# A two-layer graph network on one core: the start of the kernel put into a hand-written order on four engines

### What is the reference?

```python
def _L0(x, adj, alpha, W, b):
    A = adj * alpha[0] + eye(N)
    d = power(A.sum(axis=2), -0.5)
    norm_A = d[:, :, None] * A * d[:, None, :]
    h = einsum('bij,bjf->bif', norm_A, x)
    return relu(einsum('bnf,of->bno', h, W) + b)

def _L1(x, adj, mask, weight, w_ih, w_hh, b_ih, b_hh):
    A = (adj != 0)
    h = x
    for l in range(5):
        m = einsum('bnd,de->bne', h, weight[l])
        agg = einsum('bij,bid->bjd', A, m)
        gi, gh = agg @ w_ih.T + b_ih, h @ w_hh.T + b_hh
        r = sigmoid(gi_r + gh_r)
        z = sigmoid(gi_z + gh_z)
        n = tanh(gi_n + r * gh_n)
        h = (1 - z) * n + z * h
    return h * mask[..., None]

x = _layernorm(x + _L0(x, adj, alpha, W, b))
x = _layernorm(x + _L1(x, adj, nodemask, weight, w_ih, w_hh, b_ih, b_hh))
```

### What does the change do?

On PE, ACT, DVE and POOL the preparation and steps 0 and 1 are taken out of the loop, which now starts at slot 2, and are written out call by call. The repeated bodies become small functions with the same operations and waits. Octets 1 to 3 are handled in halves A (graphs 0 to 3) and B (graphs 4 to 7) in an interleaved order. `degree(4)` and `root_of_degree(4)`, before in slot 1, are part of the list. ACT begins with a sigmoid of one column into a tile that nothing reads. The loop from slot 2 on has the operations that it had, in their order. The waits of the new functions are those of the old lines.

```diff
 PE
             turn_top()
-            turn_adj(1, HALVES)
+            turn_adj(1, A)
+            convolve(1, A)
+            turn_adj(1, B)
+            linear(1, A)
+            convolve(1, B)
             turn_weights()
-            convolve(1, HALVES)
-            linear(1, HALVES)
+            turn_adj(2, A)
+            linear(1, B)
+            convolve(2, A)
+            turn_adj(2, B)
             pe.wait_ge(turned_set, 3)
             aggregate(0)
             message_weights()
-            turn_adj(2, HALVES)
-
-            for n in range(LAST_SLOT + 1):
...
+            convolve(2, B)
+            linear(2, A)
+
+            pe.wait_ge(msg_lo_set, LAYERS)
+            r_of_state(0)
+            linear(2, B)
+            turn_adj(3, A)
+            r_of_messages(0)
+            aggregate(1)
+            n_of_state(0)
+            convolve(3, A)
+            z_products(0)
+            turn_adj(3, B)
+            n_of_messages(0)
+            linear(3, A)
+
+            r_of_state(1)
+            convolve(3, B)
+            r_of_messages(1)
+            linear(3, B)
+            n_of_state(1)
+            aggregate(2)
+            z_products(1)
+            n_of_messages(1)
+
+            for n in range(2, LAST_SLOT + 1):
 ACT
+            act.wait_ge(consts_set, 5)
+            nc.scalar.activation(unused[:], one[:, 0:1], ACT.Sigmoid)
             take_conv(0, HALVES)
-            for b, e in HALVES:
-                normed(norms[0], norm_sems[0], 0, b, e).then_inc(x1_done, 1)
-                first_hi(0, ((b, e),))
             take_conv(1, HALVES)
+            half_norm(0, 0)
+            first_hi(0, A)
             turn_weights()
+            half_norm(0, 1)
+            first_hi(0, B)
+            take_conv(2, A)
             agg_hi_part(0)
             message_weights()
-            first_norm(1)
+            half_norm(1, 0)
+            take_conv(2, B)
+            half_norm(1, 1)
             first_hi(1, HALVES)
...
+            r_sigmoid(0)
+            agg_hi_part(1)
+            half_norm(2, 0)
+            take_conv(3, A)
+            z_sigmoid(0)
+            half_norm(2, 1)
+            first_hi(2, HALVES)
+            scale_first_state(0)
+            candidate(0)
+
+            take_conv(3, B)
+            r_sigmoid(1)
+            agg_hi_part(2)
+            half_norm(3, 0)
+            z_sigmoid(1)
+            half_norm(3, 1)
+            first_hi(3, HALVES)
 DVE
             degree(0, HALVES)
-            add_loops(0, HALVES)
+            pattern(0)
+            add_loops(0, A)
             misc()
-            pattern(0)
+            add_loops(0, B)
+            degree(1, HALVES)
             weight_bounds()
-            for b, e in HALVES:
-                residual(0, b, e)
-                first_sum(0, b, e)
-                first_statistics(0, b, e)
+            first_sums(0, 0)
+            first_sums(0, 1)
+            add_loops(1, A)
             scale_weights()
-            degree(1, HALVES)
-            add_loops(1, HALVES)
-            first_lo(0, HALVES)
+            add_loops(1, B)
+            half_statistics(0, 0)
+            half_statistics(0, 1)
+            first_sums(1, 0)
+            pattern(1)
+            degree(2, HALVES)
             state_weights()
-            pattern(1)
...
+            first_lo(0, A)
+            add_loops(2, A)
+            first_sums(1, 1)
+            first_lo(0, B)
+            half_statistics(1, 0)
+            add_loops(2, B)
+            half_statistics(1, 1)
             agg_lo_part(0)
             message_weights()
...
+            first_sums(2, 0)
+            degree(3, HALVES)
+            first_lo(1, HALVES)
+            first_sums(2, 1)
+            add_loops(3, A)
+            half_statistics(2, 0)
+            dve.wait_ge(bias_hn_set, 1)
+
+            agg_lo_part(1)
+            reset_of(0)
+            half_statistics(2, 1)
             pattern(2)
-            dve.wait_ge(bias_hn_set, 1)
+            pattern(3)
+            add_loops(3, B)
+            candidate(0)
+
+            first_sums(3, 0)
+            first_lo(2, A)
+            half_statistics(3, 0)
+            first_lo(2, B)
+            first_sums(3, 1)
+            half_statistics(3, 1)
+            degree(4, WHOLE)
+            reset_of(1)
+            agg_lo_part(2)
+            candidate(1)
+            next_state(0)
 POOL
+            root_of_degree(1, *A)
+            root_of_degree(1, *B)
+            spread(1, *A)
+            spread(1, *B)
+            half_scale(0, 0)
+            half_scale(0, 1)
+            root_of_degree(2, *A)
+            spread(2, *A)
+            root_of_degree(2, *B)
+            spread(2, *B)
+            half_scale(1, 0)
+            half_scale(1, 1)
+            root_of_degree(3, *A)
+            spread(3, *A)
+            root_of_degree(3, *B)
+            first_state(0)
+            spread(3, *B)
+            half_scale(2, 0)
+            half_scale(2, 1)
+            first_state(1)
+            update(0)
+            half_scale(3, 0)
+            half_scale(3, 1)
+            root_of_degree(4, 0, BATCH)
```

More of the change, by code:

```diff
@@ L130, in resnorm_graph_kernel @@
         minus_one = sb("minus_one", [P, BATCH])
+        unused = sb("unused", [P, 1])
         one = sb("one", [P, BATCH])
@@ L446, in aggregate, with weights_of, state_of, msgs_of @@
                 last.then_inc(agg_mm, 1)
+            def weights_of(n):
+                w_state = [(w_hh_hi[:, cols(i)], w_hh_lo[:, cols(i)]) for i in range(GATES)]
+                w_msgs = [(msg_hi[:, layer_of(n), cols(i)], msg_lo[:, layer_of(n), cols(i)]) for i in range(GATES)]
+                return w_state, w_msgs
+            def state_of(n):
+                return half[:, n % OCTETS, 0, :], half[:, n % OCTETS, 1, :]
+            def msgs_of(n):
+                return agg_hi[:, n % 2, :], agg_lo[:, n % 2, :]
+            def r_of_state(n):
+                if is_first_layer(n):
+                    pe.wait_ge(half0_in[n % 2], 16 * turned_back(n))
+                else:
+                    wait(pe, half_hi_done, pairs(n))
+                    wait(pe, half_lo_done, pairs(n))
+                wait(pe, z_done, n)
+                product(ps_rz, weights_of(n)[0][0], state_of(n), True, False)
+            def r_of_messages(n):
+                wait(pe, agg_hi_done, n + 1)
+                wait(pe, agg_lo_done, n + 1)
+                product(ps_rz, weights_of(n)[1][0], msgs_of(n), False, True).then_inc(r_mm, 1)
+            def n_of_state(n):
+                wait(pe, cand_done, n)
+                product(ps_n, weights_of(n)[0][2], state_of(n), True, True).then_inc(hn_mm, 1)
+            def z_products(n):
+                wait(pe, r_done, n + 1)
+                product(ps_rz, weights_of(n)[0][1], state_of(n), True, False)
+                product(ps_rz, weights_of(n)[1][1], msgs_of(n), False, True).then_inc(z_mm, 1)
+            def n_of_messages(n):
+                wait(pe, rh_done, n + 1)
+                product(ps_n, weights_of(n)[1][2], msgs_of(n), True, True).then_inc(in_mm, 1)
+            A, B = HALVES[:1], HALVES[1:]
             pe.wait_ge(ident_set, 2)
@@ L461, in _ @@
             message_weights()
-            turn_adj(2, HALVES)
-            for n in range(LAST_SLOT + 1):
-                if is_step(n):
[L466 to L489, removed]
+            convolve(2, B)
[21 more added lines that the diff above has]
+            for n in range(2, LAST_SLOT + 1):
+                if is_step(n):
+                    r_of_state(n)
+                    r_of_messages(n)
+                    n_of_state(n)
                 if is_step(n + 1):
@@ L494, in _ @@
                 if is_step(n):
[L495 to L502, removed]
+                    z_products(n)
+                    n_of_messages(n)
                 for o in hT_at(n):
@@ L588, in first_hi, with scale_first_state, candidate, r_sigmoid @@
                                          scale=MESSAGE_SCALE).then_inc(nat0_hi_done, (e - b) // QUAD)
+            def scale_first_state(s):
+                wait(act, h0_sum_done, octet_of(s) + 1)
+                nc.scalar.activation(h_of(s), h_of(s), ACT.Copy, scale=1.0 / MESSAGE_SCALE).then_inc(h0_done, 1)
+            def candidate(s):
+                wait(act, cand_done, s + 1)
+                wait(act, h_done, s - 1)
+                nc.scalar.activation(n_gate[:, s % 2, :], cand[:], ACT.Tanh, bias=biasT[:, 2:3],
+                                     scale=unscale[:, 2:3]).then_inc(n_done, 1)
+            def r_sigmoid(n):
+                wait(act, r_mm, n + 1)
+                wait(act, rh_done, n)
+                nc.scalar.activation(r_gate[:], ps_rz[:], ACT.Sigmoid, bias=bias_rz[:, 0:1],
+                                     scale=unscale[:, 0:1]).then_inc(r_done, 1)
+            def z_sigmoid(n):
+                wait(act, z_mm, n + 1)
+                wait(act, zdiff_done, n - 1)
+                nc.scalar.activation(z_gate[:, n % 2, :], ps_rz[:], ACT.Sigmoid, bias=bias_rz[:, 1:2],
```

(117 more changed lines are left out.)

### What does the profiler show before the change?

The page is one execution under the profiler, slowest core; times in us unless marked ns, Lnnn a source line. Parts: engine busy times, 40 slices in busy tenths (PEclk is TensorE's granted clock), DMA queues, the critical chain, the costliest instruction groups (busy, mean ns, idle before and its releaser), DMA issues. The chain is left out here.

```text
span 894.9 us, 13585 instructions
## 1 busy us (share of the span) xinstructions
PE 817.1 (91%) x4953; PEld 455.9 (51%) x4953; DVE 739.1 (83%) x888; ACT 577.5 (65%) x705; POOL 628.5 (70%) x448
## 2 busy tenths in 40 slices
PE   5778899999999899999999899999999889999970
PEld 4545455555555455555555455645555444444440
DVE  5775689898889989898889989898989977877763
ACT  2454666666758785766658875766667876566635
POOL 4457776776858986865859996866759975556564
PEclk9697899999999999999999999999999999999985
DMA  9211443253234364343224264443313244233303
GB/s 229 72 24 24 72 93 86 57 109 57 48 68 74 64 157 102 81 96 70 48 52 91 52 156 104 90 96 59 59 37 59 48 104 109 48 71 58 61 0 94
DMA packets 218462, 68.91 MB, mean 77 GB/s; under 512 B 167446, under 2 KB 218396, under 8 KB 218396
## 3 DMA queue, kind: packets, MB, share of 16 engines
q1 hardware_dynamic: 216352, 67.12, 36.1%
q10 hardware_dynamic: 2044, 0.92, 0.4%
HBM read 17.70 MB, written 8.39 MB: 29 GB/s over the span
## 5 line engine op out<-in xcount | busy, mean ns | idle before, releaser
L946 POOL TENSOR_TENSOR diff<-h,n_gate 128x1024 f32<-128x1024 f32 x80 | 195.5, 2444 | 182.9 <-ACT n_gate L611 180.0
L949 POOL TENSOR_TENSOR diff<-diff,z_gate 128x1024 f32<-128x1024 f32 x80 | 212.5, 2656 | 6.3
L834 DVE SCALAR_TENSOR_TENSOR cand<-ps_n,bias_hn,r_gate 128x1024 f32<-128x1024 f32 x80 | 102.5, 1282 | 82.4 <-PE ps_n L390 61.4
L611 ACT ACTIVATE n_gate<-cand,miscT,unscale 128x1024 f32<-128x1024 f32 x80 | 99.2, 1240 | 104.2 <-DVE cand L862 104.2
L840 DVE SCALAR_TENSOR_TENSOR half<-h,half 128x1024 f16<-128x1024 f32 x64 | 147.1, 2298 | 0.0
L640 ACT ACTIVATE z_gate<-ps_rz,bias_rz,unscale 128x1024 f32<-128x1024 f32 x80 | 96.2, 1203 | 76.0 <-PE ps_rz L390 58.8
L549 ACT ACTIVATE x<-x,shift,rstd 128x128 f32<-128x128 f32 x256 | 107.0, 485 | 24.5 <-POOL shift L923 24.5
L620 ACT ACTIVATE r_gate<-ps_rz,bias_rz,unscale 128x1024 f32<-128x1024 f32 x80 | 96.0, 1200 | 40.7 <-PE ps_rz L390 39.9
L862 DVE TENSOR_TENSOR cand<-ps_n,cand 128x1024 f32<-128x1024 f32 x80 | 97.2, 1215 | 28.4 <-PE ps_n L390 28.3
L386 PE MATMUL ps_rz<-half,w_hh_lo 128*128 128x512 f16 x320 | 95.6, 380 | 18.0 <-ACT z_gate L640 12.2
L867 DVE TENSOR_TENSOR h<-n_gate,diff 128x1024 f32<-128x1024 f32 x80 | 105.1, 1313 | 6.2 <-POOL diff L949 6.2
(11 more groups left out here) (108 smaller groups left out, 1367.4 us busy)
## 6 DMA issues: line engine op xcount, KB each, us to landing
out_dram<-x SPq DMA_DIRECT2D x16, 512.0 KB, 4.0
adj_raw<-in_adj_dram SPq DMA_DIRECT2D x15, 512.0 KB, 4.9
x<-in_x_dram SPq DMA_DIRECT2D x15, 512.0 KB, 5.6
nat<-half SPq DMA_TRANSPOSE x64, 4.2
adj_raw<-in_adj_dram SPq DMA_DIRECT2D x2, 256.0 KB, 4.7
x<-in_x_dram SPq DMA_DIRECT2D x2, 256.0 KB, 5.9
weight_in<-in_L_gnn_weight_dram ACTq DMA_DIRECT2D x1, 320.0 KB, 6.4
half<-nat SPq DMA_TRANSPOSE x16, 4.3
```

What stands on the lines that cost most here:

```text
L611: nc.scalar.activation(n_gate[:, (n - 1) % 2, :], cand[:], ACT.Tanh, bias=biasT[:, 2:3], scale=unscale[:, 2:3]).then_inc(n_done, 1)
L834: nc.vector.scalar_tensor_tensor(cand[:], ps_n[:], bias_hn[:], r_gate[:], ALU.add, ALU.mult)\
L946: nc.gpsimd.tensor_tensor(diff[:], h_of(s), n_gate[:, s % 2, :], ALU.subtract).then_inc(diff_done, 1)
L949: nc.gpsimd.tensor_tensor(diff[:], diff[:], z_gate[:, s % 2, :], ALU.mult).then_inc(zdiff_done, 1)
```

### How long did it take before?

| | |
|---|---|
| time, median of 3 runs | 894.56 us (894.04 to 896.14) |
| the profiled execution's own time | 896.7 us |
| its span in the trace | 894.9 us |
| PE busy | 817.1 us (91%) |
| DVE busy | 739.1 us (83%) |
| POOL busy | 628.5 us (70%) |
| ACT busy | 577.5 us (65%) |

### Faster or slower?

Run time went down by 1.7%.

The changed kernel takes 880.06 us, the median of 4 runs (878.71 to 881.84); the kernel before took 895.35 us in the same comparison (4 runs). The ratio is 0.9825, with a 95% interval of 0.9803 to 0.9847: faster by 13.7 to 17.6 us, 15.3 us between the medians. The profiled execution took 878.71 us, with a span of 876.9 us. It is the fastest of the four, and the one profiled before (896.7 us) lies above its median, so the 18.0 us between the two spans is on the high side.

The account below looks back on a forecast made before the run. In the first 93 us no engine is full and written order makes them wait; VectorE's work bounds the gain. About 12 us of waits, plus a little clock, less a little statistics delay, net 12.5 us: 882 us, range 875 to 889.5.

Parts of the forecast that it names:

- What is won by the tanh of step 1 stays to the end: Steady part: TensorE is busy 99.51 of 100 us there, so nothing later can win back the gain made before it.
- 13 us of waiting: Between the tanhs of steps 0 and 1: 23.2 us for a step needing about 10, so some 13 us are waiting.
- Convolutions that wait for GpSimd's spread hold the products behind them: Slots 0 and 1: TensorE waits 11.8 us, VectorE then 12.4 us for products; overlapping, about 12 us taken as won.
- A little from the clock: TensorE, slots 0 and 1: its granted clock falls to 0.57; a little gain was added, without a figure.
- Statistics of octet 0 delay its normalisation: VectorE, preparation: octet 0's statistics now come behind the weights' scaling; a little was subtracted, without a figure.
- The strongest way to the slower side: GpSimd passes octet 0's statistics delay to the first aggregation: costs 8 us, slots win 5, about 897 us; slower 0.06.
- VectorE's own work bounds it: VectorE, first 93 us: its own work limits the gain, which could not be much over 20 us.
- The table load is off the path: ScalarE: one table load moves to the start, off the path; no other operation is dropped.

### Why was the prediction right, and which terms were mis-sized?

The forecast was 882 us, from 875 to 889.5, faster; 880.06 us was measured, a gain of 15.3 us between the medians (13.7 to 17.6 by the interval) where 12.5 were expected.

**The main cause** is that octets 2 and 3 (blocks of eight graphs) go through their front part (turn, convolve, linear, sum, normalise) earlier in the written order, beside the weights and the first steps (a step is one layer of one octet, and it ends with its tanh and the update of the state). With both octets put back to their old places and the rest of the change kept, the kernel took 894.64 us against 896.09 before: 1.4 us is all that the new order of octets 0 and 1 and of the weights gives. With octet 3 alone put back it took 883.75 us. So octet 2, moved first, is worth 10.9 us and octet 3 on top of it 3.7 us. By the start of the tanh of step 1 in the traces the shares are 3.9, 10.4 and 3.9 of 18.15 us; octet 2 is the largest either way. The trace shows how: before, TensorE turned octet 3 at 62.06 us and the tanh of step 1 started 30.9 us later, at 93.00 us; in the written order the calls of that step stand among those of the octet. In the changed kernel its halves are turned at 43.06 and 51.43 us, before ScalarE normalises octet 2 (from 54.06 us), and the tanh starts at 74.85 us. The turns of octet 3, before and after:

```profile
62.06 1.04 PE L405 MATMUL ps_l<-ident,adj_raw 128*128 128x128 f32 x8
...
43.06 0.63 PE L406 MATMUL ps_l<-ident,adj_raw 128*128 128x128 f32 x4
51.43 0.60 PE L406 MATMUL ps_l<-ident,adj_raw 128*128 128x128 f32 x4
```

**What is won by the tanh of step 1 stays to the end: right.** That tanh is 18.15 us earlier in the trace, and the last of the 80 steps 17.96 us earlier. TensorE is busy 99.82 of 100 us in the steady part after, as it was before (99.51), and neither wins back nor loses anything in these traces. The forecast looked for the gain between the tanhs of steps 0 and 1, 23.2 us apart, where it counted 13 us of waiting. They are 14.14 us apart after, so 9.07 us were won there, and as much again (9.08 us) ahead of the tanh of step 0.

**Convolutions that wait for GpSimd's spread hold the products behind them: right, but mis-sized.** The forecast took the waits "in slots 0 and 1", the first two turns of the loop, 11.8 us on TensorE and 12.4 us on VectorE, as about 12 us won, and as nearly the whole gain. But 11.8 us is the total of the first 100 us; 3.6 us of it belong to octets 0 and 1 in the preparation. The waits of octets 2 and 3, in slots 0 and 1, are these four, 8.3 us:

```profile
47.78 1.16 PE L414 MATMUL ps_l<-normT,xd 128*128 128x128 f32 x8 [0.36 <-POOL xd L904]
51.73 2.08 PE L414 MATMUL ps_l<-normT,xd 128*128 128x128 f32 x8 [2.79 <-POOL xd L904]
...
69.24 2.07 PE L414 MATMUL ps_l<-normT,xd 128*128 128x128 f32 x8 [3.56 <-POOL xd L904]
72.87 2.07 PE L414 MATMUL ps_l<-normT,xd 128*128 128x128 f32 x8 [1.55 <-POOL xd L904]
```

With the degrees and spreads of octets 2 and 3 moved ahead in the kernel before, on VectorE and GpSimd alone, just these four were gone (TensorE's wait fell from 11.8 to 3.6 us), and the kernel gained 7.2 us (888.74 against 895.97). This term is 7 and not 12 us. The rest of the gain takes more of the new order than this; what each engine's order gives of it was not tried apart. The forecast named that move, octet 2 ahead of the first aggregation and the products of step 0 between the pieces of octet 3, but had no term for it. So the total came near partly by luck: one term too large by about 5 us stood in for one that was missing.

**"A little from the clock": too small.** The granted clock was 0.53 from 20 to 30 us and 0.57 from 70 to 80 us before, the lower of the two levels (1.2 GHz) for most of it, after waits of TensorE; in the changed kernel it is 0.83 and 1.00 there. The windows of 20 to 30 us, before and after:

```profile
20.00:30.00 10.00, 5.31 (x23) 4.41 (x23) 8.00 (x24) 5.16 (x11) 7.03 (x14) 0.53 0.14 33
...
20.00:30.00 10.00, 7.86 (x51) 7.19 (x51) 9.26 (x31) 4.61 (x11) 4.88 (x13) 0.83 0.09 24
```

With dummy transposes in TensorE's waits the kernel before had 1.00 in both stretches and gained 3.7 us (892.39 against 896.09). That is what the clock gave in the old order, less what the dummies may have cost. It overlaps with the other terms, and how much of the 10.9 us of octet 2 comes by the clock was not tried apart.

**"Statistics of octet 0 delay its normalisation": the delay came, its cost did not.** The second half of octet 0 is cast for the first aggregation at 31.83 us instead of 24.47, but the aggregated messages of step 0 are copied at 35.52 us instead of 36.22. These are ScalarE's rows, two before and two after:

```profile
24.47 0.63 ACT L587 ACTIVATE nat<-x 128x512 f16<-128x512 f32 x1
...
36.22 1.02 ACT L576 ACTIVATE agg_hi<-ps_agg 128x1024 f16<-128x1024 f32 x1 [1.52 <-PE ps_agg L444]
...
31.83 0.63 ACT L627 ACTIVATE nat<-x 128x512 f16<-128x512 f32 x1
...
35.52 1.02 ACT L616 ACTIVATE agg_hi<-ps_agg 128x1024 f16<-128x1024 f32 x1 [1.38 <-PE ps_agg L445]
```

Before, the first aggregation stood behind octet 1's linear product on TensorE, at 35.12 us, where octet 0 had been ready since 28.3 us. The strongest way to the slower side rested on this delay; it fell into that slack.

**"VectorE's own work bounds it" to little over 20 us: not shown.** VectorE was busy 57.0 of the 93.0 us ahead of the tanh of step 1 before, and 55.6 of 74.9 us after. Its work alone would leave some 36 us to win, and no run comes near that bound.

**The table load is off the path: right.** Without the first sigmoid the load of 1.28 us stands ahead of step 0's r again, and the kernel took 878.97 us, no more than with it.

A rival that the forecast had not named is out as well: that ScalarE holds the first steps by normalising octets 2 and 3 ahead of the tanh. With the tanh put first in the kernel before, the tanh of step 1 came 8.5 us earlier, but the time was 897.73 against 895.97 us: step 3 needs the normalised octet 3 just the same, and its tanh came at 114.52 us instead of 113.70.

### What carries over to other kernels?

Where several blocks must pass a chain of engines before a steady loop can run full, look for the start of each block's pass: start it as early as its inputs and buffers allow, beside the work of the block ahead. Once the steady loop is full, a gain at its entry lasts but for the scatter of later steps, so the start of the same operation in the first full steps shows such a change apart from that scatter; but only while the order around that operation is the same. Price a wait by what stands behind it, and count only the waits that the change touches: taking 8.2 us of wait away from the products of the first steps gave 7.2 us here, while moving the tanh of step 1 8.5 us forward gave nothing, as step 3 still waited for the same octet.

### What did the runs show of the hardware?

The steady part repeats from one kernel's trace to the next, but for two single steps, 65 and 75, that take 1.5 to 2.0 us longer in some of them. In the run without the early sigmoid step 65 took 11.76 us between tanhs, where the changed kernel took 9.91. TensorE had waited 2.05 us for the sigmoid of z just before, and the windows then show the lower clock (busy time of PE, PEld, DVE, ACT, POOL, then granted clock, DMA share, GB/s):

```profile
711.00:713.00 2.00, 2.00 (x6) 0.76 (x5) 0.02 (x1) 0.09 (x1) 1.83 (x1) 0.50 1.06 286
713.00:715.00 2.00, 2.00 (x7) 0.75 (x6) 0.00 (x0) 1.14 (x2) 1.92 (x2) 0.65 0.09 22
715.00:717.00 2.00, 2.00 (x23) 1.38 (x21) 1.49 (x2) 2.00 (x5) 0.94 (x1) 1.00 0.00 0
```

The wait alone does not settle it: in the trace before, TensorE waited 2.06 us at the same place, the clock stayed at 1.00, and step 65 took 10.07 us. Step 75 has another cause in the run with octets 2 and 3 put back: there TensorE waited 2.1 us for a transposing transfer of the state, and the clock was 1.00. Such a step may come or not in the same loop: the time from the tanh of step 1 to the last one was 771.95 us before, 772.14 us after, and 773.28 to 774.93 us in the runs with the octets put back, with the dummy transposes and without the sigmoid. The matmuls of 512 columns in that stretch follow each other at 0.85 us a pair (711.06, 711.91 and 712.76 us) at the lower clock. At the full clock they follow at 0.43 us (84.79, 85.22 and 85.65 us before). The Trainium skill, TensorE: Matmul & The Clock Gate, Part 1, section "Wait — 56ns, not 53.3ns?", gives 426.7 ns from one start to the next at the lower clock and 215.7 ns at the full one; the traces agree.

Also unexpected: a lower clock need not cost anything. Before, the products of z of step 2 ran at half speed from 95.37 to 98.76 us, and yet the tanhs of steps 1 and 2 lay 10.11 us apart, against 10.12 us after, at the full clock. In both, the tanh of step 2 stands behind ScalarE's scaling of the octet's first state, which waits for GpSimd and starts 9.15 us (9.16 us after) behind the tanh of step 1.
